# A mixture-of-experts stage whose shared units move into the tail of attention, whose second product runs in plain fp32 on a weight addressed by a register, and whose results return in token order

### What is the reference?

```python
# x: 8 x 512 tokens of 128
x = layernorm(x + attention(x))          # 16 heads of 8, rotary, paged causal mask
normed = x * rsqrt(mean(x**2) + 1e-8) * norm_weight
shared = relu(normed @ sw1 + sb1) @ sw2 + sb2              # 128 -> 512 -> 128, every token
probs  = sigmoid(normed @ router_w.T)                      # 8 experts
scores, idx = top_k(probs, 2); w = scores / (sum(scores) + 1e-6)
routed = sum over the token's two experts of w * (relu(normed @ ew1[e] + eb1[e]) @ ew2[e] + eb2[e])
out = layernorm(x + shared + routed)
```

### Which lines change?

The 16 shared units are issued from the step at which the last batch's attention ends, among the steps that finish and route that batch. The first weight alone is split; the second product is 8 plain fp32 matmuls of 128x128 with the relu's result as the stationary side, so that `g_hi`, `g_lo`, the copy of the second weight and the turn back are gone. PE reads the expert's number into a register before each of these products and takes the second weight straight from where it was loaded. Each row that is scattered carries four more words (its first row number, its token, its two shares); from them DVE works out for each unit where its rows belong and by what they are weighted (five small operations), scales the result, and POOL writes it by two indirect DMAs for each unit to a DRAM tensor in token order. At the end 16 plain loads bring those rows back, POOL adds each pair, DVE adds and takes the statistics, POOL works out the scale and shift, and ACT applies them, one batch at a time.

```diff
-    SPLIT = {f: STEPS + 3 * n for n, f in enumerate([*range(1, NE + 1), 0])}
+    SPLIT = {f: STEPS - 6 + 2 * f for f in range(NE + 1)}
+    SHARED = {m: STEPS + 3 * m for m in range(N_SHARED)}
+    PLAN = FINISH[B - 1] + 42
...
-        b2_row = sb("b2_row", [NE + 1, P])
-        b2T = sb("b2T", [P, NE + 1])
+        b2_rows = sb("b2_rows", [P, NE + 1, E])
...
+            sp.wait_ge(s_padtile, 1)
+            dma(rows_of(xs_dram, NE * ROWS), pad[:, :, :]).then_inc(s_pad, 16)
...
+            for u in range(N_TILES):
                 sp.wait_ge(s_table, 1)
                 row = nc.sync.value_load(table[0:1, 1, u:u + 1], min_val=0, max_val=NE * ROWS)
                 sp.wait_ge(s_pad, 16 * (NE + 1))
                 for i in range(2):
                     sp.wait_ge(s_scatter[i], 16 * TOPK * QT * (B // 2))
                 sp.wait_ge(s_turn, u - 2)
+                sp.wait_ge(s_meta, 5 * (u - 2))
                 dma(x_in[u % 3][:, :, :], rows_of(xs_dram, row)).then_inc(s_xs[u % 3], 16)
 
-            for u in range(3):
-                fetch(u)
-            for i in range(-1, N_UNITS + 7):
-                if 3 <= i + 3 < N_TILES:
-                    fetch(i + 3)
-                if 0 <= i - 3 < N_TILES:
-                    u = i - 3
-                    sp.wait_ge(s_y, u + 1)
-                    dma(rows_of(ys_dram, u * FT), y_out[u % 3][:, :, :]).then_inc(s_ys[u % 3], 16)
-                if 0 <= i - 6 - N_TILES < N_SHARED:
-                    m = i - 6 - N_TILES
-                    sp.wait_ge(s_final, m + 1)
-                    dma(out.rearrange("b (q p) e -> p (b q) e", p=P)[:, 2 * m:2 * m + 2, :],
-                        x_tok[:, 2 * m:2 * m + 2, :]).then_inc(s_out, 16)
-            sp.wait_ge(s_out, 16 * N_SHARED)
+            for r in range(3):
+                sp.wait_ge(s_ys[r], 16 * 2 * len(range(r, N_TILES, 3)))
+            sp.wait_ge(s_o, N_SHARED + N_TILES)
+            sp.wait_ge(s_wlo, NE + 1)
+            for b in range(B):
+                for k in range(TOPK):
+                    first = k * NT * P + b * T
+                    dma(y_pair[:, b, k, :, :],
+                        ys_dram[first:first + T, :].rearrange("(q p) e -> p q e", p=P)).then_inc(s_yin[b], 16)
+            out_v = out.rearrange("b (q p) e -> b p q e", p=P)
+            for b in range(B):
+                sp.wait_ge(s_final, QT * (b + 1))
+                dma(out_v[b], x_tok[:, b * QT:(b + 1) * QT, :]).then_inc(s_out, 16)
+            sp.wait_ge(s_out, 16 * B)
...
+            def hidden(n, w, xh, xl):
+                for i in range(2):
+                    bank = psum[:, (2 * n + i) % 4, :]
+                    pe.wait_ge(s_g, 2 * (n - 2) + i + 1)
+                    for c in range(2):
+                        at = slice((2 * i + c) * P, (2 * i + c + 1) * P)
+                        dst = bank[:, c * FT:(c + 1) * FT]
+                        mm(dst, w[:, 0, at], xh, start=True, stop=False)
+                        mm(dst, w[:, 0, at], xl, start=False, stop=False)
+                        ins = mm(dst, w[:, 1, at], xh, start=False, stop=True)
+                    ins.then_inc(s_hid, 1)
+
+            def project_out(n, w2):
+                bank = psum[:, 4 + n % 2, :]
+                pe.wait_ge(s_g, 2 * n + 2)
+                pe.wait_ge(s_y, n - 1)
+                for j in range(2):
+                    for t4 in range(HT):
+                        ins = mm(bank[:, j * P:(j + 1) * P], g_f[n % 2][:, t4, j * P:(j + 1) * P], w2[:, t4, :],
+                                 start=(t4 == 0), stop=(t4 == HT - 1))
+                ins.then_inc(s_o, 1)
...
+                for m in due(SHARED, step):
+                    flat = lambda a: a[:, pair_of(m), :].rearrange("p q t -> p (q t)")
+                    pe.wait_ge(s_exp, GROUPS * SLOTS)
+                    pe.wait_ge(s_max, GROUPS * SLOTS)
+                    pe.wait_ge(s_wlo, 1)
+                    pe.wait_ge(s_xnlo, m // 2 + 1)
+                    hidden(m, w1_split[:, 0, :, :], flat(xnT_hi), flat(xnT_lo))
+                for m in due(SHARED, step, 3):
+                    pe.wait_ge(s_outT, GROUPS)
+                    project_out(m, w_sb[:, 0, H:W].rearrange("p (t o) -> p t o", o=E))
+
...
+            for i in range(-1, N_TILES + 1):
+                if i + 1 < N_TILES:
+                    u = i + 1
+                    bank = psum[:, 6 + u % 2, :]
+                    pe.wait_ge(s_xs[u % 3], 16 * (u // 3 + 1))
+                    pe.wait_ge(s_xlo, u - 1)
+                    turn(bank[:, 0:P], x_in[u % 3][:, 0, 0:E], ident[:, :])
+                    turn(bank[:, P:2 * P], x_in[u % 3][:, 1, 0:E], ident[:, :]).then_inc(s_turn, 1)
+                if 0 <= i < N_TILES:
+                    pe.wait_ge(s_xlo, i + 1)
+                    pe.wait_ge(s_w1, i + 1)
+                    hidden(N_SHARED + i, w1_cur[i % 2], x_hi[i % 2][:, :], x_lo[i % 2][:, :])
+                if 0 <= i - 1:
+                    expert = nc.tensor.value_load(table[0:1, 0, i - 1:i], min_val=0, max_val=NE - 1)
+                    project_out(N_SHARED + i - 1, w_sb[:, bass.ds(expert + 1, 1), H:W].squeeze(1)
+                                .rearrange("p (t o) -> p t o", o=E))
...
+            def relu(n, bias):
+                for t4 in range(HT):
+                    k, c = divmod(t4, 2)
+                    act.wait_ge(s_hid, 2 * n + k + 1)
+                    act.wait_ge(s_o, n - 1)
+                    ins = activate(g_f[n % 2][:, t4, :], psum[:, (2 * n + k) % 4, c * FT:(c + 1) * FT],
+                                   ACT.Relu, bias=bias(t4))
+                    if c == 1:
+                        ins.then_inc(s_g, 1)
...
+                    activate(w1_split[:, f, 0, :], w_sb[:, f, 0:H], ACT.Copy).then_inc(s_whi, 1)
+                for m in due(SHARED, step, 1):
+                    relu(m, lambda t4: b1T[:, t4:t4 + 1])
...
+                if 0 <= i:
+                    expert = nc.scalar.value_load(table[0:1, 0, i:i + 1], min_val=0, max_val=NE - 1)
+                    relu(N_SHARED + i, lambda t4: b1T[:, bass.ds((expert + 1) * HT + t4, 1)])
+
+            for b in range(B):
+                act.wait_ge(s_frstd, 2 * b + 2)
+                for t in range(b * QT, (b + 1) * QT):
+                    activate(x_tok[:, t, :], x_tok[:, t, :], ACT.Identity, bias=f_shift[:, t:t + 1],
+                             scale=f_rstd[:, t:t + 1]).then_inc(s_final, 1)
...
+                    v.tensor_copy(row_of[:, :, tiles], row_f[:, :, :])
+                    v.tensor_copy(xn[b % 2][:, :, E], row_f[:, 0, :])
+                    v.tensor_copy(xn[b % 2][:, :, E + 2], share[:, 0, :])
+                    v.tensor_tensor(xn[b % 2][:, :, E + 3], share[:, 1, :], share[:, 0, :], ALU.subtract
+                                    ).then_inc(s_rows, 1)
...
+                for m in due(SHARED, step, 4):
+                    dve.wait_ge(s_o, m + 1)
+                    dve.wait_ge(s_xn, m // 2 + 1)
+                    v.tensor_tensor(x_tok[:, pair_of(m), :],
+                                    psum[:, 4 + m % 2, 0:FT].rearrange("p (j e) -> p j e", j=2),
+                                    x_tok[:, pair_of(m), :], ALU.add).then_inc(s_y, 1)
+
+                if step == PLAN:
+                    plan_tiles()
...
+            for i in range(-1, N_TILES + 2):
+                if i + 1 < N_TILES:
                     u = i + 1
                     expert[u] = v.value_load(table[0:1, 0, u:u + 1], min_val=0, max_val=NE - 1)
-                    dve.wait_ge(s_hid, 2 * (u - 1))
+                    dve.wait_ge(s_hid, 2 * (N_SHARED + u - 1))
                     v.tensor_copy(w1_cur[u % 2][:, :, :],
-                                  w_split[:, bass.ds(expert[u] + 1, 1), 0, :, :].squeeze(1)).then_inc(s_w1, 1)
-                if 0 <= i - 1 < N_UNITS:
-                    u = i - 1
-                    dve.wait_ge(s_g, 2 * u + 2)
-                    dve.wait_ge(s_o, u - 1)
-                    v.tensor_copy(g_hi[u % 2][:, :, :], g_f[u % 2][:, :, :]).then_inc(s_ghi, 1)
-                    if u >= N_TILES:
-                        dve.wait_ge(s_ghi, u + 1)
-                        v.tensor_tensor(g_lo[u % 2][:, :, :], g_f[u % 2][:, :, :],
-                                        g_hi[u % 2][:, :, :].bitcast(F32), ALU.subtract).then_inc(s_glo_s, 1)
-                if 0 <= i + 1 < N_TILES:
+                                  w1_split[:, bass.ds(expert[u] + 1, 1), :, :].squeeze(1)).then_inc(s_w1, 1)
+                if 0 <= i - 2:
+                    u, n = i - 2, N_SHARED + i - 2
+                    dve.wait_ge(s_o, n + 1)
+                    dve.wait_ge(s_ys[u % 3], 16 * 2 * (u // 3))
+                    v.tensor_tensor(y_out[u % 3][:, :, :],
+                                    psum[:, 4 + n % 2, 0:FT].rearrange("p (j e) -> p j e", j=2),
+                                    b2_rows[:, bass.ds(expert[u] + 1, 1), :].broadcast_to([P, 2, E]), ALU.add
+                                    ).then_inc(s_y, 1)
```

(143 more changed lines are left out.)

299 lines of the change are left out of this document (75 added, 224 removed).

### What did one profiled run look like?

The page is one execution under the profiler, slowest core; times in us unless marked ns, Lnnn a source line. Parts: engine busy times, 40 slices in busy tenths (PEclk is TensorE's granted clock), DMA queues, the critical chain, the costliest instruction groups (busy, mean ns, idle before and its releaser), DMA issues.

```text
span 834.5 us, 12543 instructions
## 1 busy us (share of the span) xinstructions
PE 601.8 (72%) x4119; PEld 362.2 (43%) x4119; DVE 622.7 (75%) x1397; ACT 373.6 (45%) x772; POOL 360.2 (43%) x302
## 2 busy tenths in 40 slices
PE   4055289999899898998978782158888888953762
PEld 1011133343434443343433321157777777853651
DVE  6464467669888778987864326859999999853987
ACT  1000116566565555654647573135555555521430
POOL 1317322214271551814132326335555555477783
PEclk9995859899998989989999997569999999975985
DMA  4431203030311303111140300121222221112222
GB/s 105 143 72 38 88 33 98 25 97 24 104 44 37 81 31 104 44 55 66 46 137 9 105 4 26 41 79 58 64 64 61 63 64 52 41 49 57 67 61 61
DMA packets 63550, 52.14 MB, mean 62 GB/s; under 512 B 7089, under 2 KB 57958, under 8 KB 63486
## 3 DMA queue, kind: packets, MB, share of 16 engines
q1 hardware_dynamic: 59390, 42.95, 17.9%
q0 software_dynamic: 4096, 8.40, 3.5%
HBM read 30.48 MB, written 19.27 MB: 60 GB/s over the span
## 4 chain that ended last, share of the span: by engine, by line
PE 29%; DVE 22%; POOL 19%; issue 11%; SPq 6%; ACT 6%; DMA 4%; another core or an unknown queue 1%; ACTq 1%; DVEq 0%; POOLq 0%
POOL g_lo L1259 8%; PE psum L499 7%; PE psum L529 6%; DVE mx L879 6%; POOL outT L1249 6%; PE psum L513 5%; DVE g_hi L1132 4%; SPq L397 3%; ACT probs L729 2%; ACT g_f L828 2%; PE psum L600 2%; DMA scr_qk<-parts 1%; PE psum L609 1%; DVE x_tok L951 1%; DMA recycled<-scr_qk 1%
## 5 line engine op out<-in xcount | busy, mean ns | idle before, releaser
L729 ACT ACTIVATE probs<-psum 128x512 f32<-128x512 f32 x320 | 182.7, 598 | 151.8 <-PE psum L499 131.2
L879 DVE TENSOR_REDUCE mx<-psum 128x1 f32<-128x128 f32 (+2 forms) x384 | 176.1, 505 | 79.5 <-PE psum L513 71.0
L1259 POOL TENSOR_TENSOR g_lo<-g_f,g_hi 128x1024 fp32r<-128x1024 f32 x39 | 93.1, 2388 | 79.2 <-DVE g_hi L1132 79.2
L828 ACT ACTIVATE g_f<-psum,b1T 128x256 f32<-128x256 f32 x220 | 87.3, 475 | 78.0 <-POOL g_lo L1259 46.2
L1240 POOL DMA_INDIRECT xs_dram<-xn,row_of x64 | 66.9, 1045 | 104.1 <-DVE row_of L1036 89.2
L513 PE MATMUL psum<-recycled 128*128 128x384 bf16 (+2 forms) x320 | 79.2, 316 | 43.5 <-DMA recycled<-scr_qk 26.5
L529 PE MATMUL psum<-probs,v_aug 128*9 128x512 f32 (+3 forms) x1024 | 96.4, 452 | 0.0
L1156 DVE CAST w_cur<-w_split 128x1024 fp32r x39 | 96.2, 2467 | 0.0
L499 PE MATMUL psum<-recycled 128*128 128x384 bf16 (+2 forms) x320 | 79.5, 313 | 10.5 <-ACT probs L729 8.5
L1249 POOL DMA_INDIRECT outT<-ys_dram,row_y x64 | 67.9, 1061 | 28.0 <-issue 17.6
L1198 POOL TENSOR_TENSOR raw<-raw,cos_sb 128x512 f32<-128x512 f32 x16 | 20.3, 1271 | 109.8 <-PE psum L600 109.7
(11 more groups left out here) (177 smaller groups left out, 1359.3 us busy)
## 6 DMA issues: line engine op xcount, KB each, us to landing
recycled<-scr_qk SPq DMA_DIRECT2D x120, 64.0 KB
scr_qk<-parts SPq DMA_DIRECT2D x16, 384.0 KB, 2.3
x_in<-xs_dram SPq DMA_DIRECT2D x39, 128.0 KB, 2.1
ys_dram<-y_out SPq DMA_DIRECT2D x39, 128.0 KB, 1.8
stack<-scr_qk SPq DMA_DIRECT2D x72, 64.0 KB
recycled<-in_L_ffn_ew SPq DMA_DIRECT2D x16, 256.0 KB
x_tok<-in_L_attn_x SPq DMA_DIRECT2D x8, 256.0 KB, 4.3
out<-x_tok SPq DMA_DIRECT2D x16, 128.0 KB
```

What stands on the lines that cost most here:

```text
L729: activate(probs[:, probs_at(X, s), :], psum[:, EXP_BANKS[n % 2], :], ACT.Exp).then_inc(s_exp, 1)
L828: ins = activate(g_f[u % 2][:, t4, :], psum[:, 2 + (2 * u + k) % 4, c * FT:(c + 1) * FT], ACT.Relu, bias=bias)
L879: ins = v.tensor_reduce(mx[b % 2][:, qt, h:h + 1], bank[:, at:at + (qt + 1) * P], AXIS_X, ALU.max)
L1259: g.tensor_tensor(g_lo[u % 2][:, :, :], g_f[u % 2][:, :, :], g_hi[u % 2][:, :, :].bitcast(F32), ALU.subtract).then_inc(s_glo_r, 1)
```

### How long did it take before?

| | us |
|---|---|
| median of 3 runs (lowest, highest) | 833.85 (829.75, 833.88) |
| the profiled execution's own time | 836.12 |
| its span | 834.5 |
| PE / PE weight load busy | 601.8 / 362.2 |
| DVE busy | 622.7 |
| ACT / POOL busy | 373.6 / 360.2 |
| `w2_cur` copies, DVE, 39 | 96.2, 2467 ns each |
| `g_lo`, POOL, 39 | 93.1, 2388 ns each |
| `w1_cur` copies, DVE, in the expert stage | 680 ns each |
| gathers of the results, POOL, 64 | 67.9, 1061 ns each |

### What did the forecast say?

Where the change acts, the kernel was taken as bound first by a circle of DVE and POOL, then by POOL alone. 834 - 12 (routed units) + 20 (later start) - 71 (end) = 771; predicted 770 us, range 742 to 802.

### Faster or slower?

Run time went down by 8.9%.

The changed kernel takes 754.77 us (median of ten, 753.91 to 764.07) against 831.7 us before. The two longest of the ten, 763.87 and 764.07 us, fell in a slower state; the ratio, 0.9115 with a 95% interval of 0.907 to 0.916, is taken without them. The change makes the kernel faster by 77 us. The execution that was profiled took 749.22 us, 5.6 us less than the median, with a span of 747.9 us; the one before took 836.12 us, 4.4 us more than its median.

The account below looks back on a forecast made before the run.

Parts of the forecast that it names:

- The end: Last stage: with gathers and shared units gone, loads and eight batches take 40 us in place of 111, 71 saved.
- The shared units go where PE was idle: Before the routed units: 16 shared units, 53 us of PE, do not quite fit; first routed unit 20 us later, about 572.
- A unit takes 3.9 us, 12 us saved: Routed units: PE's work of 3.6 us and some 0.3 for the register load make 3.9; 39 x 0.32 = 12 us saved.
- the register load: PE in each routed unit: reading the register was put at some 0.3 us of the unit's 3.9 us.
- The fp32 product itself: Second product on PE: eight records took 1.16 us, so 16 at 0.12 us make about 1.9 us.
- the circle that bounded it: Routed units before: a unit takes 4.22 us, the distance of two g_lo operations, whose end releases the next relu.

### Why was the prediction right, and where its terms were off?

The prediction said 770 us, 742 to 802; the kernel took 754.8 us, within the range and on the side of faster. **The main cause of the outcome is the last stage, from the first fetched result to the end, which went from 108.8 to 36.1 us; it accounts for 72.7 of the 86.6 us between the two traces (the medians are 77 us apart).** The routed stage gave 26.3 us, and its later start took 12.4 back.

*The end, forecast 71 us less: right, measured 72.7.* The forecast took the gathers and the shared units together out of it, and the runs show that it needs both. The 64 indirect gathers on POOL start 1.25 us apart, 80 us in all; replaced by plain loads of fixed rows they saved 31 us, because DVE, busy 19 us of 20 with the shared units' splits and the sums by token tile, came next. The shared units left out alone saved 8 us. Without both the kernel took 775.3 us, 60 less, with a last stage of 54.1 us. In the changed kernel the 64 gathers have become 78 indirect writes, and these run on POOL beside the routed units, where PE is the limit. The remaining 18 us, down to 36.1, I put down to the form of the last stage: sums and norm by batch and not by tile, and the last scaling on ACT. No run changes that alone; it is read from the traces. Per batch of 512 tokens DVE now has 0.69 + 0.86 + 0.38 + 0.17 + 1.24 us, 3.3 in all, in place of 6.2 (49.3 us over 8 batches in the kernel without gathers and shared units).

*The shared units go where PE was idle, forecast 20 us of later start: the size is not refuted, but the step was not needed.* The first routed unit came 12.4 us later than in the trace of before. Six kernels that are alike up to there begin their routed units between 542.2 and 553.2 us and the changed one at 562.4, so the delay is 9 to 20 us. With the shared units put back behind the routed ones in the changed kernel, the routed units began 23.0 us earlier, the end grew by only 17.8 us, and the kernel took 748.0 us, less than the changed kernel's 754.8; by the ratios to the kernel before, 0.898 against 0.912, it is 11 us less. The idle time of PE before the routed units and the idle time of PE in the last stage are worth about the same; the move fills the one and opens the other, and gains nothing. I read "idle PE" off one stretch and did not ask what PE would do in the new last stage.

*A unit takes 3.9 us, 12 us saved: the term that was mis-sized.* It takes 3.43 us where nothing disturbs it, and from the first to the last turn 133.7 us for 38 distances, 3.52 on average; the routed stage became 26.3 us shorter, twice the forecast. Before, 4.22 us was the distance of an undisturbed unit too, and the average 154.5 / 38 = 4.07; so 20.8 of the 26.3 us lie between the turns and 5.5 behind the last one, a part that the forecast left out. Of the 0.47 us by which a unit was put too high, 0.3 were the register load, which costs nothing in the changed kernel: from 640 to 700 us PE is busy for 60.00 of 60 us, and with the weight copied by DVE instead an undisturbed unit takes 3.43 us as well. That kernel took 761.3 us, so the register is the better way, if by little. The rest is rounding up: a unit is 30 records on PE, 3.43 / 30 = 0.114 us each, where 0.12 and more were put.

*The fp32 product itself: the price was right, its effect alone was not seen.* Eight records that took 1.16 us, 0.145 each, were read as 0.12 each, 1.9 us for 16. That is right because only the last record of a row of them shows its whole length, 0.27 us: the product takes 1.95 us with it and 1.79 us up to the next matmul. The Trainium skill, FP8 and Floating Point Precision, section TensorE Precision Notes, gives four passes for a true fp32 matmul; an estimate from it is 4 x 128 columns at 2.4 GHz, 0.21 us, and the trace has 1.79 / 8 = 0.22 us for each. But the prediction took for granted that taking away `g_hi`, `g_lo` and the copy would shorten the unit, as they were the circle that bounded it. Put alone into the kernel before, the fp32 product made it 32 us slower (867.6 us): the distance grew from 4.22 to 5.01 us, since the product now holds the relu's buffer and stood last in PE's round, two units behind; 0.33 us of each distance is idle time of PE that coincides with the register load, 12.8 us in all. Issued one unit earlier, it brought 3.98 us, and the kernel took 826.0 us, 10 less than before. The changed kernel has that order, and it is a condition of the gain.

*Contention left out of the forecast.* In the first eight routed units POOL also adds a bias to `x_tok`. Three rows of the timeline of the changed kernel, and the group of DVE's operation over 570 to 700 us:

```profile
582.52 1.85 DVE L1109 TENSOR_TENSOR y_out<-y_out,y_share 128x256 f32<-128x256 f32 x1
582.80 1.28 POOL L1241 TENSOR_TENSOR x_tok<-x_tok,b_rows 128x512 f32<-128x512 f32 x1
...
587.82 0.33 PE L694 MATMUL psum<-ident,x_in 128*128 128x128 f32 x1 [0.68 <-DMA x_in<-xs_dram]
```

```profile
L1109 DVE TENSOR_TENSOR y_out<-y_out,y_share 128x256 f32<-128x256 f32 x36 | 24.4, 678 | 0.0
```

DVE's product takes 1.85 us beside it and 0.41 us alone, so the group's mean of 678 ns is that of neither; its bookkeeping is late, the next rows are fetched late, and PE waits, so that seven distances in this stretch are 3.8 to 4.7 us, together 5.5 us more than seven of 3.43. The Trainium skill, SBUF — State Buffer, section Who interferes with whom, says that a DVE operation with both inputs in SBUF contends with GpSimd's reads for a port pair that one of them holds alone; the rows agree, DVE's operation, though begun 0.28 us earlier, ending 0.29 us behind POOL's. That this costs the kernel time is read from the trace and was not tried by a run. The same can be seen in the copy of the second weight before, which took 2.47 us beside `g_lo`, while the first weight's copy, of the same 128x1024, took 0.68 us. And it stands in the last stage, on its longest chain:

```profile
727.26 1.24 DVE f_shift L1152
```

This operation on 128x4 numbers takes 1.24 us in the five batches in which it begins beside POOL's addition of a pair (the one shown within 0.06 us), and 0.16 us in the other three and in all eight with the shared units behind. The difference, 1.08 us in five batches, is 5.4 us of a stage that DVE bounds; what it would bring to part the two was not tried.

### What carries over to other kernels?

When a stage is bound by one engine and a second chain of nearly its length is hidden behind it, price both before taking one away: here 8 and 31 us alone were 60 us together. Taking a copy out of a pipeline also takes out a buffer: whoever reads the original now holds it, so ask where that reader stands in its engine's round, and move it if it stands last. A mean over a group can be of two kinds of cases and tell neither: 678 and 782 ns here were 0.4 us alone and 1.85 us beside POOL. Moving work into an engine's hole pays only if the place that it leaves is not a hole too.

### What did the runs show of the hardware that I had not expected?

PE takes the moving operand of an fp32 matmul at an address from a register that it loaded shortly before. Where PE has matmuls queued, this leaves no gap: the load, 0.30 us on the sequencer, begins 1.6 us ahead, the first matmul of the new product follows 0.12 us behind the last of the one before, and a unit takes 3.43 us with PE busy throughout. Where PE stands waiting just before, as in the kernel before with the fp32 product in its old place, 0.33 us of idle time lie in front of the product in 38 of 39 units; the load falls into the same stretch of time.

A copy of 128x512 fp32 by DVE took 0.41 to 0.48 us beside POOL's indirect writes, and 1.85 us beside POOL's addition of 128x512. The groups of the indirect writes, the changed kernel's first and that of the kernel with the copy second, both from 570 to 700 us:

```profile
L1235 POOL DMA_INDIRECT ys_dram<-y_out,y_row x72 | 71.7, 995 | 67.9 <-DVE second L1118 55.4 <-issue 11.4 <-DVE y_out L1109 1.2
```

```profile
L1240 POOL DMA_INDIRECT ys_dram<-y_out,y_row x64 | 68.5, 1071 | 67.6 <-DVE second L1123 56.3 <-issue 9.5 <-DVE y_out L1114 1.5
```

The means of 995 and 1071 ns hide that the median is about the same in both, 958 and 964 ns; 10 of the 72 writes take over 1.05 us in the one and 27 of the 64 in the other, and what they meet there isn't shown.
